# Softmax sums moved ahead of the probability product, transposes on other PSUM banks, and a second buffer for the attention output

### What does this kernel compute?

```python
xn = _layernorm(x, axis=-1)
x = x + attn(xn, Wq, Wk, Wv, Wf, g_norm_w, Wo) + ffn(xn, W_r, W_k, W_v, mu_r, mu_k)

# attn: H = 4 heads, K = V = 256, M = 64 slots
q = _swish((x @ Wq).reshape(b, t, H, K))
k = _swish((x @ Wk).reshape(b, t, H, K))
v = (x @ Wv).reshape(b, t, H, V)
f = jax.nn.log_sigmoid((x @ Wf).reshape(b, t, H, M)) / GATE_LOGIT_NORMALIZER
s = 1.0 - jnp.exp(f)
def step(carry, inp):
    hk, hv = carry
    q_t, k_t, v_t, s_t, g_t = inp
    ge = jnp.exp(g_t)
    hk = hk * ge[:, :, None, :] + k_t[..., :, None] * s_t[..., None, :]
    logits = jnp.einsum('bhk,bhkm->bhm', q_t * scale, hk)
    p = jax.nn.softmax(logits, axis=-1)
    hv = hv * ge[..., :, None] + s_t[..., :, None] * v_t[..., None, :]
    o_t = jnp.einsum('bhm,bhmv->bhv', p, hv)
    return ((hk, hv), o_t)
o = o * jax.lax.rsqrt(jnp.mean(o * o, axis=-1, keepdims=True) + NORM_EPS) * g_norm_w
return o.reshape(b, t, H * V) @ Wo

# ffn
xr = mu_r * x + (1.0 - mu_r) * x_prev
xk = mu_k * x + (1.0 - mu_k) * x_prev
r = jax.nn.sigmoid(jnp.einsum('btc,dc->btd', xr, W_r))
k_act = jnp.square(jax.nn.relu(jnp.einsum('btc,dc->btd', xk, W_k)))
out = r * jnp.einsum('btc,dc->btd', k_act, W_v)
```

### Which lines change?

Four things are edited. In `emit_R_ha` the sums `ssm4` and reciprocals `rs4` come before the product `Pt_sb` instead of after `Bm_sb`, and the counter `bm_done` that the output matmuls wait for is now that of `Bm_sb` itself. The first half of the k transposes goes to pT2 and the second half to pT, where both went to pT2; the transposes of `Pt_sb` go to pT2 instead of pT. The output of a chunk with odd number is kept in `kT_sb`, whose k transposes have been used by then, instead of `o_bf`. The squares of a chunk wait also for the previous chunk's `v3_`, the last reader of `ssq`.

```diff
--- before.py
+++ after.py
@@ -279,7 +279,8 @@
         pC_free = [0]
         scT_free = [0]
         krelu_free = [0]
-        obf_free = [0]
+        obf_free = [0, 0]
+        v3_prev = [0]
         xnbf_free = [0]
         kactT_free = [0]
         xnT_ready = [(0, 0)]
@@ -664,7 +665,7 @@
             sme_done = val("S")
 
             for half in range(2):
-                bank = ptb(1)
+                bank = ptb(1 - half)
                 for ii in range(4):
                     i = half * 4 + ii
                     w = bank_gates(bank) if ii == 0 else ()
@@ -677,12 +678,16 @@
                    waits=[("T", tdone), ("T", scT_free[0])], inc="S")
                 reader(bank, "S")
             kt_done = val("S")
+            em("vector", lambda e: e.reduce_sum(
+                out=ssm4, in_=sm_e.rearrange("p (h m) -> p h m", h=4), axis=AX),
+               waits=[("S", sme_done)])
+            em("vector", lambda e: e.reciprocal(out=rs4, in_=ssm4), waits=[("V", val("V"))])
             em("vector", lambda e: e.tensor_tensor(
                 out=Pt_sb[:], in0=sm_e, in1=lam_sb[:, j * 256:(j + 1) * 256], op=ALU.mult),
-               waits=[("S", sme_done), ("V", val("V"))], inc="V")
+               waits=[("V", val("V"))], inc="V")
             pt_done = val("V")
 
-            bank = ptb(0)
+            bank = ptb(1)
             for h in range(4):
                 w = (bank_gates(bank) + [("V", pt_done)]) if h == 0 else ()
                 tr(bank[0:64, h * 128:(h + 1) * 128], Pt_sb[:, h * 64:(h + 1) * 64], identb[:],
@@ -705,11 +710,6 @@
                                                    in1=mask4[:], op=ALU.mult),
                waits=[("T", b_done)], inc="V")
             reader(pB, "V")
-            em("vector", lambda e: e.reduce_sum(
-                out=ssm4, in_=sm_e.rearrange("p (h m) -> p h m", h=4), axis=AX),
-               waits=[("V", val("V"))])
-            em("vector", lambda e: e.reciprocal(out=rs4, in_=ssm4), waits=[("V", val("V"))],
-               inc="V")
             return dict(c=c, first=first, par=par, j=j, bm_done=val("V"),
                         pt_done=pt_done, kt_done=kt_done,
                         rs4=rs4, v2_=v2_, v3_=v3_, sc4=sc4)
@@ -773,6 +773,7 @@
                        start=True, stop=True, waits=w,
                        inc="T" if (h == 3 and ii == 1) else None)
             hk_done = val("T")
+            st["hk_done"] = hk_done
             if first:
                 em("vector", lambda e: e.tensor_copy(out=hk_sb[:], in_=pF[:, 0:512]),
                    waits=[("T", hk_done), ("V", val("V"))])
@@ -798,10 +799,14 @@
             spp_done, letc_done = st["spp_done"], st["letc_done"]
             rs4, v2_, v3_, sc4 = st["rs4"], st["v2_"], st["v3_"], st["sc4"]
 
-            em("scalar", lambda e: e.copy(out=o_bf[:, 0:512], in_=pD[:, 0:512]),
-               waits=[("T", oD_done), ("T", obf_free[0])], inc="S")
+            ob = (o_bf, kT_sb)[par]
+            w0 = [("T", oD_done), ("T", obf_free[par])]
+            if par == 1:
+                w0.append(("T", st["hk_done"]))
+            em("scalar", lambda e, ob=ob: e.copy(out=ob[:, 0:512], in_=pD[:, 0:512]),
+               waits=w0, inc="S")
             reader(pD, "S")
-            em("scalar", lambda e: e.copy(out=o_bf[:, 512:1024], in_=pE[:, 0:512]),
+            em("scalar", lambda e, ob=ob: e.copy(out=ob[:, 512:1024], in_=pE[:, 0:512]),
                waits=[("T", o_done)], inc="S")
             reader(pE, "S")
             ocp_done = val("S")
@@ -839,11 +844,11 @@
 
             sq_hist = {}
             for h in range(4):
-                w = [("S", ocp_done)] if h == 0 else (
+                w = [("S", ocp_done), ("V", v3_prev[0])] if h == 0 else (
                     [("S", sq_hist[h - 2])] if h >= 2 else ())
-                em("scalar", lambda e, h=h: e.activation(
+                em("scalar", lambda e, h=h, ob=ob: e.activation(
                     out=sqs[:, (h % 2) * 256:(h % 2) * 256 + 256],
-                    in_=o_bf[:, h * 256:(h + 1) * 256], func=AF.Square,
+                    in_=ob[:, h * 256:(h + 1) * 256], func=AF.Square,
                     accum_out=ssq[:, h:h + 1]),
                    waits=w, inc="S" if h == 3 else None)
                 sq_hist[h] = val("S")
@@ -851,6 +856,7 @@
             em("vector", lambda e: e.tensor_tensor(out=v3_, in0=ssq[:], in1=v2_, op=ALU.mult),
                waits=[("S", sq_done), ("V", val("V"))], inc="V")
             v3_done = val("V")
+            v3_prev[0] = v3_done
             em("scalar", lambda e: e.activation(out=rstd4[:], in_=v3_, func=AF.Ln,
                                                 scale=1.0 / 256.0, bias=c_eps[:, 0:1]),
                waits=[("V", v3_done)])
@@ -863,9 +869,9 @@
             obf_pair = []
             for h in range(4):
                 w = [("V", val("V"))] if h == 0 else ()
-                em("vector", lambda e, h=h: e.tensor_scalar_mul(
-                    out=o_bf[:, h * 256:(h + 1) * 256],
-                    in0=o_bf[:, h * 256:(h + 1) * 256], scalar1=sc4[:, h:h + 1]),
+                em("vector", lambda e, h=h, ob=ob: e.tensor_scalar_mul(
+                    out=ob[:, h * 256:(h + 1) * 256],
+                    in0=ob[:, h * 256:(h + 1) * 256], scalar1=sc4[:, h:h + 1]),
                    waits=w, inc="V" if h % 2 == 1 else None)
                 if h % 2 == 1:
                     obf_pair.append(val("V"))
@@ -876,12 +882,13 @@
             c, first, par = st["c"], st["first"], st["par"]
             obf_pair = st["obf_pair"]
 
+            ob = (o_bf, kT_sb)[par]
             for r in range(2):
                 bank = ptb(r)
                 for ii in range(4):
                     i = r * 4 + ii
                     w = (bank_gates(bank) + [("V", obf_pair[r])]) if ii == 0 else ()
-                    tr(bank[:, ii * 128:(ii + 1) * 128], o_bf[:, i * 128:(i + 1) * 128],
+                    tr(bank[:, ii * 128:(ii + 1) * 128], ob[:, i * 128:(i + 1) * 128],
                        identb[:], waits=w, inc="T" if ii == 3 else None)
                 tdone = val("T")
                 em("scalar", lambda e, r=r, b=bank, j=j: e.copy(
@@ -890,7 +897,7 @@
                    waits=[("T", tdone)], inc="S")
                 reader(bank, "S")
             oT_done = val("S")
-            obf_free[0] = val("T")
+            obf_free[par] = val("T")
 
             for h2 in range(2):
                 bank = (pC, pF)[h2]
```

### What does the profiler show before the change?

The page is one execution under the profiler, slowest core; times in us unless marked ns, Lnnn a source line. Parts: engine busy times, 40 slices in busy tenths (PEclk is TensorE's granted clock), DMA queues, the critical chain, the costliest instruction groups (busy, mean ns, idle before and its releaser), DMA issues.

```text
span 1893.8 us, 22990 instructions; the slowest of 8 cores (1887.6 to 1893.8 us)
## 1 busy us (share of the span) xinstructions
PE 1282.5 (68%) x8172; PEld 778.1 (41%) x8172; DVE 788.3 (42%) x1825; ACT 511.3 (27%) x1105; POOL 81.7 (4%) x112
## 2 busy tenths in 40 slices
PE   2406595867759586775958677595867759586774
PEld 1203362534426253442625344362534426253442
DVE  2335434354343435434343543434354343435433
ACT  1102232323223232322323232232323223232322
POOL 1000000000000000000000000000000000000000
PEclk9757596867859587785958778695867859587786
DMA  5770000000000000000000000000000000000000
GB/s 174 244 255 23 11 12 34 12 23 23 23 12 12 34 12 23 23 23 12 12 34 12 23 23 23 14 10 33 12 23 23 23 12 12 34 12 23 23 1 23
DMA packets 19136, 65.77 MB, mean 35 GB/s; under 512 B 2256, under 2 KB 3664, under 8 KB 19024
## 3 DMA queue, kind: packets, MB, share of 16 engines
q0 software_dynamic: 12736, 47.19, 7.0%
q1 hardware_dynamic: 6288, 17.12, 2.6%
HBM read 47.52 MB, written 16.78 MB: 34 GB/s over the span
## 4 chain that ended last, share of the span: by engine, by line
PE 53%; DVE 21%; ACT 10%; issue 8%; DMA 5%; DVEq 1%; ACTq 0%; SPq 0%; POOL 0%; POOLq 0%
PE pB L167 17%; PE pA L167 15%; PE pC L167 8%; PE pF L167 4%; PE pT L172 3%; PE pD L167 3%; DVE hv L829 3%; PE pE L167 3%; DVE lnscr L296 2%; ACT xn_bf L887 2%; DVE fstage L583 1%; DVE Bm_sb L704 1%; DVE tmp L578 1%; DVE hv_bf L834 1%; ACT L500 1%
## 5 line engine op out<-in xcount | busy, mean ns | idle before, releaser
L167 PE MATMUL pC<-wo_sb,xn_bf 128*128 128x512 bf16 x256 | 111.3, 613 | 28.5 <-ACT xn_bf L887 28.5
L661 ACT ACTIVATE t_l<-t_e,t_linv 128x256 f32<-128x256 f32 x32 | 16.2, 508 | 377.9 <-DVE t_linv L644 377.9
L167 PE MATMUL pA<-wrt_sb,fstage 128*128 128x512 bf16 x256 | 62.2, 387 | 67.1 <-DVE xtail L468 67.1
L172 PE MATMUL pT<-identb_sb,xn_bf 128*128 128x128 bf16 x256 | 32.4, 307 | 90.1 <-DVE xnT L359 48.7
L492 DVE TENSOR_TENSOR Am_sb<-pD,mask_sb 128x512 bf16<-128x512 f32 x16 | 11.1, 692 | 179.3 <-PE pD L167 179.2
L167 PE MATMUL pD<-v_sb,spp 128*64 128x256 bf16 x64 | 19.6, 409 | 97.1 <-ACT o_bf L801 97.1
L172 PE MATMUL pT<-identb_sb,k_sb 128*128 128x128 bf16 x256 | 32.6, 268 | 75.4 <-ACT kT_sb L675 75.4
L507 DVE CAST l_hi<-t_l 128x512 bf16<-128x512 f32 x16 | 6.8, 427 | 181.6 <-ACT t_l L503 181.6
L906 DVE TENSOR_TENSOR ob<-pC,fstage 128x512 f32<-128x512 f32 x32 | 22.1, 692 | 136.8 <-PE pC L167 136.8
L167 PE MATMUL pA<-wvt_sb,xnT 128*128 128x512 bf16 x256 | 60.4, 378 | 25.3 <-DVE xnT L534 17.8
L887 ACT COPY xn_bf<-pT 128x512 bf16<-128x512 bf16 x64 | 34.5, 589 | 157.6 <-PE pT L172 157.5
(11 more groups left out here) (162 smaller groups left out, 2692.4 us busy)
## 6 DMA issues: line engine op xcount, KB each, us to landing
out<-ob POOLq DMA_DIRECT2D x32, 512.0 KB, 2.9
xb<-x POOLq DMA_DIRECT2D x30, 512.0 KB, 4.2
stage<-wq POOLq DMA_DIRECT2D x2, 1024.0 KB, 7.9
fstage<-wq SPq DMA_DIRECT2D x2, 1024.0 KB, 8.7
fstage<-wk SPq DMA_DIRECT2D x2, 1024.0 KB, 6.4
stage<-wk POOLq DMA_DIRECT2D x2, 1024.0 KB, 5.6
fstage<-wv SPq DMA_DIRECT2D x2, 1024.0 KB, 6.3
stage<-wv POOLq DMA_DIRECT2D x2, 1024.0 KB, 6.7
```

What stands on the lines that cost most here:

```text
L167: e.matmul(out=o, lhsT=l, rhs=r, start=st, stop=sp),
L172: lambda e, o=out_ap, i=in_ap, d=ident: e.transpose(out=o, in_=i, identity=d),
L661: em("scalar", lambda e: e.activation(out=sm_e, in_=sm_lg, func=AF.Exp, scale=SCALE, bias=nmS4[:, 0:1]), waits=[("V", nms_done)], inc="S")
```

### How long did it take before?

| What | Value |
| --- | --- |
| time, median of 2 | 1894.46 us (1894.45 to 1894.47) |
| the profiled execution's own time | 1895.35 us |
| its span on the slowest core | 1893.8 us |
| spans of all 8 cores | 1887.6 to 1893.8 us |
| busy share of TensorE matmuls (PE) | 68% |
| busy share of VectorE (DVE) | 42% |
| busy share of ScalarE (ACT) | 27% |
| mean granted TensorE clock, slowest core | 0.764 |
| chain of waits that ended last, by engine | PE 53%, DVE 21%, ACT 10%, issue 8%, DMA 5% |

### What did the forecast say?

It took the kernel, where the change acts, as bound by one chain of short steps across engines, not by throughput; 0.19 and 0.39 us won make 0.58 us per super-chunk, 9.3 us over 16, giving 1885 us (1878 to 1893).

### What happened to the run time?

The edit hardly moved the run time (-0.41%).

The changed kernel takes 1887.54 us (median of 9 runs, 1886.29 to 1889.08) against 1895.08 us for the kernel before in the same session. The ratio is 0.9959, with a 95% interval of 0.9948 to 0.9970: 0.41% faster, or 7.8 us of 1895.08 (5.7 to 9.9 us by the interval).

A forecast was written before the change was run, and what follows sets the result against it.

The forecast's parts named there:

- The arithmetic of moving the sums: Sums and reciprocals, both chunks: 0.81 us removed behind Bm, about the same 0.80 us added ahead of Pt.
- The role of the banks: k transposes on two banks: second half is through before the later Pt, so Pt's waiting losses go, 0.58 us per super-chunk.
- The terms: Waits of finished Pt for TensorE, less 0.14 us handoff: 0.19 us in first chunk, 0.39 us in second.
- the rival to the prediction: Output projections: later clock return, second halves at half speed, 1.7 us more per super-chunk, about 1912 us; no separate chance given.
- The output buffer: Second output buffer, second chunk's output copy: should give nothing, as the first buffer had been free long before.

The follow-up runs named there:

- sums dropped: Changed kernel with the sums and reciprocals ahead of Pt left out, so the softmax is not divided by its sums: 1866.55 us, ratio 0.9839 to the kernel before.

### Why was the prediction nearly right?

The forecast was 1885 us (1878 to 1893) and the time was 1887.54 us. The expected gain was 9.3 us; the measured one 7.8 us (5.7 to 9.9). A super-chunk below is 256 rows, worked as two chunks; there are 16. Pt is the product of the softmax exponentials with the decay (`Pt_sb`), Bm the masked matrix that the output matmuls read (`Bm_sb`), and the sums are the row sums of the softmax with their reciprocals. Averages are over super-chunks 3 to 15 of all 8 cores.

**The main cause of the gain.** Before, TensorE reached the transposes of Pt late: the second half of the k transposes stood ahead of them in its order and could start only when ScalarE had emptied the one bank both halves used, so finished Pt sat waiting for TensorE. These rows of the kernel before show it:

```profile
1060.64 0.56 ACT L675 COPY kT_sb<-pT 128x512 bf16<-128x512 bf16 x1
...
1061.35 0.38 PE L172 MATMUL pT<-identb_sb,k_sb 128*128 128x128 bf16 x4 [3.17 <-ACT kT_sb L675]
```

Pt was ready at 1061.33 us and its transposes started at 1061.66. The chain of waits runs through ScalarE's copy and not through Pt (start, length, what):

```profile
1060.64 0.57 ACT kT_sb L675
1061.21 0.14 issue
1061.35 0.74 PE pT L172 x8
1062.18 0.43 DVE PtT_sb L691
```

That wait is what the change removed. It is shown by two kernels that each had only one part of the change: with the PSUM banks alone changed the kernel took 1885.23 us (ratio 0.9934), with the sums alone moved 1887.17 us (0.9945), and the whole change gave 0.9959. A super-chunk's two stretches from the softmax exponential to the first output matmul together went from 13.14 us to 12.36 with the banks alone and to 12.42 with the moved sums alone and with the whole change. The intervals of the three ratios overlap, so no order among them is claimed from the times.

**The arithmetic of moving the sums was nearly right.** The prediction set 0.81 us that leave the place behind Bm against 0.80 us that are added ahead of Pt, so that only the former wait of Pt is won. Behind Bm, 0.83 and 0.82 us went in the two chunks on average. Ahead of Pt, the two instructions take 0.80 us from their start to Pt's, but they start a little sooner after the exponential than Pt did (0.61 us after its start, where Pt started 0.67 us after it), so Pt came only 0.75 and 0.76 us later. Doing the sums twice lengthened each chunk by 0.80 us, so they are still paid there. Taken off the chain of the first chunk (behind Bm, with the output matmuls not waiting for them) they shortened it by 0.94 us, of which 0.75 us are Pt's earlier start and the rest the clock over its transposes, and the kernel took 1880.13 us, ratio 0.9905.

**The role of the banks was wrong.** The prediction put the gain down to the new banks, which let the k transposes finish before the later Pt. With the sums ahead of Pt they did so on the old banks too, 0.34 us early (1057.24 against 1057.58 us), and the kernel with the moved sums alone matched the changed one within 0.01 us in every stretch. The two parts are two ways to the same gain, not steps of one: the banks bring TensorE forward to Pt, the moved sums bring Pt back to TensorE.

**The terms were 0.20 us too small, and luck made up for it.** Read from one super-chunk the two waits of Pt were 0.19 and 0.39 us. On average its transposes started 1.50 and 1.64 us after the exponential, and 1.25 us with the banks alone, where nothing was in their way: the waits were 0.25 and 0.39 us (in the first chunk 0.19 us where Pt's transposes ran at the full clock, as in the super-chunk that was read, and 0.36 us where they did not). With these, and the 0.75 and 0.76 us by which Pt came later, its transposes started 0.50 and 0.37 us later than before; taken from the 0.83 and 0.82 us won behind Bm this leaves 0.78 us per super-chunk, where 0.58 were forecast. Two losses that the forecast's sum did not count nearly cancelled this. Between Pt's transposes and Bm 0.06 us went (0.09 lost in the first chunk by the clock, 0.03 won in the second), and in the output projections 0.13 us. 0.61 us were measured in all, the rest being within 0.02 us.

The loss in the first chunk shows in single super-chunks, one of each kernel, where the first chunk won only 0.06 us (4.85 to 4.79 us from exponential to output matmul): Pt's transposes came after the clock had fallen and took 0.60 us instead of 0.41. In the view of stretches (span, length, busy time of PE, PEld, DVE, ACT and POOL, granted clock, DMA share, GB/s) the granted clock over them is 1.00 before and 0.50 after:

```profile
1061.66:1062.07 0.41, 0.41 (x6) 0.25 (x4) 0.00 (x0) 0.24 (x1) 0.00 (x0) 1.00 0.94 360
```

```profile
1058.22:1058.82 0.60, 0.59 (x4) 0.37 (x4) 0.00 (x0) 0.00 (x0) 0.00 (x0) 0.50 1.05 423
```

The first row is of the kernel before, the second of the changed one. The transposes started 1.43 us after the exponential before and 1.98 us after it now, and the fall of the clock lay between the two. Over all, Pt's transposes of the first chunk started at the full clock in 62% of the super-chunks before and in 18% in the changed kernel.

**The clock took a share, as the rival to the prediction said, but a small one.** The rival was that TensorE's return to full speed in the output projection would come later relative to the work, at 1.7 us per super-chunk. That price fits the second half of one projection: eight of its matmuls took 3.57 us at half speed and 1.89 us at full speed in the kernel before. For both projections, as the rival was worded, it would be twice that. What happened was smaller. The first projection grew by 0.27 us on average, as the rise came 4.28 us after its first matmul instead of 3.73, while the second shrank by 0.14: 0.13 us net, to rounding. The whole run gained a little less than these super-chunks, 0.55 us per super-chunk over all 15 steps between the first and last softmax exponential. The rest of the distance from 9.3 to 7.8 us lies within the interval of the ratio, and what comes before the first exponential (171 to 181 us on the cores of the changed kernel) spreads by more than it.

The Trainium skill, page "TensorE: Matmul & The Clock Gate", Part 1, says that the activity monitor runs free of the kernel, so that the number of slow matmuls before the rise varies from run to run. The traces agree as far as they go: the same 16 matmuls of the first projection took 5.15 to 6.54 us in one execution of the changed kernel, by super-chunk and core, and 5.49, 5.69 and 6.37 us in single super-chunks of three kernels whose code for them is the same. There is one trace of each kernel, so variation from run to run is not shown. How much of any change the clock gives back is not settled either: I expected that a super-chunk could not fall under 109.1 us, and with the sums dropped some took 107.05 us.

**The output buffer was right.** Forecast to give nothing, it gave a ratio of 1.0011 (0.9984 to 1.0037) by itself.

### What carries over to other kernels?

When a short side computation shares a chain with a queue on another engine, first ask which of the two inputs of the meeting point is late. Here Pt waited for TensorE by a few tenths of a microsecond; either making TensorE earlier or giving Pt's engine something else to do in that time was worth about the same, and doing both was worth no more. The larger prize was to take work off the chain where nothing needs it yet (ratio 0.9905 against 0.9959 for the change): signal the consumer from the result it reads, not from whatever the producer's engine does next.

Before a second buffer is added, look for an instruction whose wait ended with the release of the first; here there was none, and the buffer bought nothing that could be measured.

### What did the runs show of the hardware that I had not expected?

Outside the two stretches from softmax to output matmul and the two output projections, a super-chunk kept its length to 0.08 us (86.37 to 86.45 us), on the average of all cores of each of eight kernels. The output projections did not: 10.73 to 11.32 us for the same 32 matmuls, by where the rise from 1.2 to 2.4 GHz fell in them. In the first projection the average length follows the average time from its first matmul to the rise: 5.49 us at 3.73, 5.60 at 3.95, 5.66 at 4.08, 5.71 at 4.18, 5.76 at 4.28 and 6.10 at 4.97 us (the kernel before, sums dropped, sums twice, banks alone, the changed kernel, sums off the chain). So a change of the chain showed up at anything from 0.67 to 1.28 times its own size: 0.83 us per super-chunk for 0.78 us with the banks alone, 1.08 for 1.61 with the sums off the chain (0.67), 1.91 for 2.38 with the sums dropped, and 2.04 for 1.60 with the sums done twice instead of once (1.28); the first three are against the kernel before, the last against the changed one.

In the kernel before and in the changed one the length of a super-chunk, from the third on, moved between about 109.1 and 111.1 us. In each trace five of the eight cores did so in nearly the same sequence (to 0.3 us); why the length moves is not shown. In any case a single super-chunk is no measure of a change of half a microsecond.
